# Expert layer of a graph network: the second product in three passes of split parts, and scatters three tiles late

## Chip, cores and metric

The kernel runs on one core of a Trainium2 chip. The metric is the device time of one execution in microseconds (us), the median of several runs. Engines are named as in the profile: PE is TensorE (PEld its weight loads, PEq its sequencer), DVE is VectorE, ACT is ScalarE, POOL is GpSimd, SP is SyncE.

## What is computed

Two graph attention layers and two feed-forward layers with experts on 6250 nodes of 256 features, each added to its input. The change touches the first feed-forward layer, which sends each node to its two best of eight experts:

```python
logits = jnp.einsum('bsd,de->bse', xn, Wr) + br
top_vals, top_idx = jax.lax.top_k(logits, K)          # K = 2 of E = 8
w = jax.nn.softmax(top_vals, axis=-1)
...
h = jax.nn.gelu(jnp.einsum('bsd,dh->bsh', xn, W1[e]) + b1[e], approximate=False)   # 256 -> 512
y_e = jnp.einsum('bsh,hd->bsd', h, W2[e]) + b2[e]                                  # 512 -> 256
y = y + y_e * w_full[..., e, None]
```

## The kernel before

The program is a row of stages with a barrier between them: `begin` (projection of layer 0), `edges` 0, `middle`, `edges` 1, `nodes1`, `ffn1`. `middle` holds four pieces, each engine running its part of them one after the other: `dispatch` (node sums of the first graph layer, norm, logits, and a scatter of every node row to the regions of its two experts in `xs`), `route` (on VectorE, a table of which expert and which rows each tile has), `experts`, and `table1` (sum of the two expert results, norm, projection for the second graph layer, and clears of the accumulator `acc`).

`experts` (from L1991) runs NT = 56 tiles of 256 rows. What each engine does is an order written out by hand; there is no planner. For a tile t, with a buffer of two places (q = t % 2) for nearly everything:

- SyncE loads the rows `xs` (L2035), once the tile two before has been transposed and its destinations copied.
- TensorE, in each step t: transposes of tile t+2 (L2083, 4 matmuls); `up(t+1)`, the first product (L2093): 24 matmuls in float32r (fp32r), where each factor is split into a high part, rounded to fp32r, and the rest, and the three products high x high, high x low and low x high are summed (`PASSES`); `down(t)`, the second product (L2105), in plain float32: 8 matmuls, which the profile lists as 16 records, with the weights `k.w2` addressed by the expert's number in a register.
- VectorE, `scale(t+2)`: destinations to integers in `ex_dest` (L2169, four places), scaling from PSUM (L2174), conversion of the high part (L2178), subtraction for the low part (L2181); then `evict(t)` (L2189), which adds the bias to the second product in PSUM and writes `out`.
- ScalarE, `gelu(t)`: four gelus of 128x256 (L2137), in two pairs, each pair once its half of the first product is done; then `high(t+2)`, the high part of the next W1 (L2127, 128x1024); then `clear(t)`, a piece of the accumulator (L2142).
- GpSimd: bias of the first product (L2062), which waits for the gelus of tile t-2; then the low part of W1 (L2066, a subtraction of 128x1024), which waits for the high part; then `spread(t-2)`, two indirect DMAs (L2048) that scatter the finished rows of tile t-2 to `yab` in DRAM. A spread waits for its eviction and for the landing of the spread before.

`hT`, `out` and `b2` lie in the spare rows of the accumulator; `k.w2` holds the eight experts' second weights in the arena. `b1`, gamma and beta are loaded ahead. In `route`, ScalarE has only the exponential of the softmax (L1941), and VectorE a chain of some 25 small operations (L1951 to L1986); the tables are announced before its last three. In `table1` ScalarE clears 8 partitions of the accumulator's third row in 49 pieces (L829), and VectorE weights and adds the expert results (L693).

The line the change is about:

```python
nc.tensor.matmul(psY[q][:, s, :], hT[:, q, c, s * P:(s + 1) * P],
                 k.w2[:, bass.ds(e, 1), c, :].rearrange("p o n -> p (o n)"), start=(c == 0), stop=(c == KH - 1))
```

## Time and profile before

| | |
|---|---|
| Median of 3 runs | 3510.95 us (3510.47 to 3515.87) |
| The profiled execution | 3519.7 us, its span 3517.9 us |
| TensorE matmul busy | 2985.7 us, 85% of the span |
| VectorE busy | 2643.6 us, 75% |
| ScalarE busy | 2305.9 us, 66% |
| GpSimd busy | 2105.1 us, 60% |
| Instructions | 82425 |

Times in the rows are us from the start of the span, and ns where a mean or a duration is marked so. A share of busy time is an average over stages with different limits. A row of the timeline gives the start, the length from the first to the last end, the engine, line and operation, output and inputs, and how many instructions were merged; in brackets stands how long the engine had been idle, and what ended that. Matmul records overlap: their spacing, not their length, is what one costs.

### The profile page before, as it was taken

Reading aid. Unit: us, or ns where it says so; the run is one execution under the profiler, and the core shown is the slowest. Engines: PE = TensorE matmul, PEld = TensorE weight load, DVE = VectorE, ACT = ScalarE, POOL = GpSimd, SP = SyncE. Lnnn points to the kernel's source line nnn. Section 1 sums busy time; section 2 is a strip of 40 time slices with the busy share of each in tenths; the row PEclk is TensorE's granted clock in tenths of the full one; section 3 lists DMA queues with packets and bytes.
Section 4 is the critical chain, followed back from the end, with each engine's and each line's share of the span. In section 5 each row is a group of like instructions: output and inputs, shape, how many; then the busy total and the mean of one; then the engine's idle time right before and its main releaser. Section 6 shows DMA issues by size and latency. Waiting matters only on the chain. (4 is left out here: it accounts for less than half of the span.)

```text
span 3517.9 us, 82425 instructions
## 1 busy us (share of the span) xinstructions
PE 2985.7 (85%) x22671; PEld 2247.0 (64%) x22671; DVE 2643.6 (75%) x8437; ACT 2305.9 (66%) x8890; POOL 2105.1 (60%) x2224
## 2 busy tenths in 40 slices
PE   6399999999999864899966489999999999864998
PEld 5266666666666553799955266666666666534998
DVE  6389888888888776344455399999999999884777
ACT  3267676677677533344423399999999999863765
POOL 3677777777777246566631677777777777262000
PEclk9699999999999855899988699999999999956999
DMA  7655555555554156322248555555555555252222
GB/s 185 139 143 135 137 142 136 135 143 136 136 142 129 47 190 202 104 79 79 79 141 250 132 150 150 145 147 142 142 147 144 142 142 142 65 159 75 67 69 66
DMA packets 534216, 460.41 MB, mean 131 GB/s; under 512 B 315116, under 2 KB 457058, under 8 KB 533789
## 3 DMA queue, kind: packets, MB, share of 16 engines
q0 software_dynamic: 90400, 250.88, 25.6%
q1 hardware_dynamic: 442429, 204.60, 23.0%
q8 instruction: 172, 2.82, 0.3%
q14 instruction: 255, 2.09, 0.2%
q10 hardware_dynamic: 960, 0.01, 0.0%
HBM read 378.47 MB, written 76.70 MB: 129 GB/s over the span
## 5 line engine op out<-in xcount | busy, mean ns | idle before, releaser
L904 POOL DMA_INDIRECT e1g<-rows,srcE x832 | 811.3, 975 | 264.7 <-issue 244.2
L1185 ACT ACTIVATE e1msg<-e1g,e1wt 128x32 f32<-128x32 f32 x4160 | 913.4, 306 | 83.2 <-PE ps L1198 79.9
L904 POOL DMA_INDIRECT e0g<-rows,srcE x832 | 805.3, 968 | 259.6 <-issue 249.1
L1173 DVE TENSOR_TENSOR acc<-acc,ps 128x384 f32 x1664 | 896.0, 538 | 69.7 <-PE ps L1198 56.4
L1185 ACT ACTIVATE e0msg<-e0g,e0wd 128x64 f32<-128x64 f32 x2704 | 686.6, 334 | 74.7 <-PE ps L1198 60.0
L1197 PE MATMUL ps<-e0onehot,e0msg 128*128 128x128 f32 x3328 | 624.0, 313 | 10.7 <-issue 4.7
L1197 PE MATMUL ps<-e1onehot,e1msg 128*128 128x128 f32 x3328 | 578.5, 297 | 55.6 <-DVE e1msg L1147 52.6
L1197 PEld LDWEIGHTS ps<-e0onehot,e0msg 128*128 128x128 f32 x3328 | 464.3, 202 | 120.1 <-issue 66.3
L1197 PEld LDWEIGHTS ps<-e1onehot,e1msg 128*128 128x128 f32 x3328 | 439.8, 192 | 158.1 <-issue 84.8
L1198 PE MATMUL ps<-e0onehot,e0wt 128*4 128x128 f32 x1664 | 334.3, 284 | 0.0
L1198 PE MATMUL ps<-e1onehot,e1wt 128*8 128x128 f32 x1664 | 326.9, 278 | 0.0
L1144 DVE TENSOR_SCALAR e1onehot<-ps,e1relc 128x128 f32<-128x128 f32 x832 | 281.5, 338 | 0.0
L1144 DVE TENSOR_SCALAR e0onehot<-ps,e0relc 128x128 f32<-128x128 f32 x832 | 280.1, 337 | 0.0
L2137 ACT ACTIVATE acc<-ps,ex_b1s 128x256 f32<-128x256 f32 x224 | 94.0, 471 | 212.1 <-PE ps L2093 212.0
L2105 PE MATMUL ps<-f0w,acc 128*128 x896 | 202.2, 379 | 0.0
L2048 POOL DMA_INDIRECT yab<-acc,ex_dest x112 | 117.7, 1051 | 127.0 <-DVE acc L2189 103.3
L2189 DVE TENSOR_TENSOR acc<-ps,acc 128x512 f32<-128x512 f32 x56 | 38.7, 692 | 204.1 <-PE ps L2105 204.1
L1495 POOL DMA_INDIRECT xs<-n0y,n0rows x98 | 97.3, 993 | 143.1 <-DVE n0rows L1604 79.4
L2105 PEld LDWEIGHTS ps<-f0w,acc 128*128 128x128 f32 x896 | 166.0, 190 | 20.5
L2093 PE MATMUL ps<-ex_xp,ex_w1p 128*128 128x256 f32 x1344 | 176.4, 288 | 3.0 <-DVE ex_xp L2181 1.9
L2093 PEld LDWEIGHTS ps<-ex_xp,ex_w1p 128*128 128x128 f32 x1344 | 166.3, 193 | 4.4 <-DVE ex_xp L2181 2.3
L1198 PEld LDWEIGHTS ps<-e1onehot,e1wt 128*8 128x8 f32 x1664 | 89.9, 96 | 100.9 <-issue 1.6
(349 smaller groups left out, 4775.7 us busy)
## 6 DMA issues: line engine op xcount, KB each, us to landing
e0relrow<-rel_rows SPq DMA_DIRECT2D x52, 512.0 KB
e1relrow<-rel_rows SPq DMA_DIRECT2D x52, 512.0 KB
ex_xs<-xs SPq DMA_DIRECT2D x56, 257.0 KB, 2.8
e0g<-rows,srcE POOLq DMA_INDIRECT x832
e0edw<-edst SPq DMA_DIRECT2D x832, 3.0 KB
e1g<-rows,srcE POOLq DMA_INDIRECT x832
e1edw<-edst SPq DMA_DIRECT2D x832, 6.0 KB
t_ya<-yab SPq DMA_DIRECT2D x24, 512.0 KB, 6.7
```

What stands on the lines that cost most here:

```text
L904: nc.gpsimd.indirect_dma_start(g[:, u, j, :], None, k.rows, bass.IndirectOffsetOnAxis(ap=row, axis=0),).then_inc(S(f"gathered{u}"), 16)
L1144: nc.vector.tensor_scalar(onehot[:, j % NSLOT, :], psI, relc[:, u, j:j + 1], None, ALU.is_equal).then_inc(S("onehot"), 1)
L1173: nc.vector.tensor_tensor(window, window, aggr[j % NSLOT], ALU.add).then_inc(S("added"), 1)
L1185: last = nc.scalar.activation(msg[:, j % NSLOT, h * DH:(h + 1) * DH], g[:, u, j, h * DH:(h + 1) * DH], ACT.Copy, scale=weight(u, j)[:, h, :])
L1197: nc.tensor.matmul(aggr[q][:, s, :], msg[:, q, s * P:(s + 1) * P], onehot[:, q, :], start=True, stop=True)
L1198: nc.tensor.matmul(aggr[q][0:H, KD, :], hj(wt[:, u, :])[:, :, j], onehot[:, q, :], start=True, stop=True).then_inc(S("summed"), 1)
L1495: nc.gpsimd.indirect_dma_start(k.xs, bass.IndirectOffsetOnAxis(ap=rows[0:n, uy, b, j:j + 1].bitcast(U32), axis=0), y[0:n, uy, b, j, :], No ...
L2048: nc.gpsimd.indirect_dma_start(k.yab, bass.IndirectOffsetOnAxis(ap=dest[:, t % 4, s:s + 1].bitcast(U32), axis=0), out[:, t % 2, s, :], Non ...
L2093: last = nc.tensor.matmul(psH[q][c], w1p[:, q, v, h, c * P:(c + 1) * P], xp[:, q, w, h, :], start=(h == 0 and m == 0), stop=(h == KD - 1 a ...
L2105: last = nc.tensor.matmul(psY[q][:, s, :], hT[:, q, c, s * P:(s + 1) * P], k.w2[:, bass.ds(e, 1), c, :].rearrange("p o n -> p (o n)"), sta ...
L2137: last = nc.scalar.activation(hT[:, q, c, :], psH[q][c], ACT.Gelu, bias=b1s[:, q, c:c + 1])
L2189: nc.vector.tensor_tensor(out[:, q, :, :], psY[q], b2[:, bass.ds(e, 1), :].to_broadcast([P, SUB, D]), ALU.add).then_inc(S("evicted"), 1)
```

## The change

The second product is done as the first one is: `w2p` holds a high and a low part of all eight experts' W2 in fp32r, made once in `route` (ScalarE copies, VectorE subtracts) in the place of the accumulator; `hp` holds the high and low part of the hidden units, made for each tile (ScalarE copies each half of the gelus, VectorE subtracts in a new step `split_h`, ahead of `scale`); `down` runs 24 matmuls in three passes. `hT`, `hp` and `out` move to where `k.w2` lay, so ScalarE's first step in `experts` waits for the last of the weight splits. The clears in `experts` go, and those of `table1` cover the whole accumulator. GpSimd scatters a tile three tiles late instead of two, and the destinations have eight places instead of four.

```diff
@@ -71,6 +71,8 @@
 NT = (2 * N + E * (ROWS_OF_TILE - 1)) // ROWS_OF_TILE
 MOST = -(-N // ROWS_OF_TILE)
 REGION = (MOST + 1) * ROWS_OF_TILE
+DEST_RING = 8
+SPREAD_LAG = 3
 
 
 PASSES = ((0, 0), (0, 1), (1, 0))
@@ -150,7 +152,9 @@
     with k.root:
         k.ps = k.root.enter_context(nc.psum_tensor("ps", [P, 8, 512], F32))
 
-        k.acc = k.sb("acc", [P, 3, PADN])
+        k.acc_at = -(-(SBUF_END - k.nc.sbuf_bytes_remaining) // 32) * 32
+        k.sb("acc_arena", [P, 3 * PADN + 8])
+        k.acc = k.nc.alloc_sbuf_tensor_at("acc", [P, 3, PADN], F32, offset=k.acc_at)
         k.ident = k.sb("ident", [P, P])
         k.iota = k.sb("iota", [P, P])
         k.iota_b = k.sb("iota_b", [P, P], BF16)
@@ -190,6 +194,7 @@
                 k.sb("arena", [P, (AT_END - 4 * 5 * TILES) // 4])
                 k.w1 = k.at("f0w1", AT_W1, [P, E, KD, HID])
                 k.w2 = k.at("f0w2", AT_W2, [P, E, KH, D])
+                k.w2p = k.nc.alloc_sbuf_tensor_at("f0w2p", [P, E, KH, 2, D], F32R, offset=k.acc_at)
                 k.share = k.sb("share", [P, NB, 2])
                 k.best = k.sb("best", [P, NB, 2])
                 k.run = k.sb("run", [P, 1, E])
@@ -826,7 +831,7 @@
         def clear(m):
             cols = slice(m * CLEAR, min(PADN, (m + 1) * CLEAR))
             if cols.start < PADN:
-                nc.scalar.copy(k.acc[0:H, KD, cols], k.zero[0:H, :].to_broadcast([H, cols.stop - cols.start])).then_inc(S("cleared"), 1)
+                nc.scalar.copy(k.acc[:, :, cols], k.zero[:, :].rearrange("p (h n) -> p h n", h=1).to_broadcast([P, 3, cols.stop - cols.start])).then_inc(S("cleared"), 1)
 
         root(0)
         root(1)
@@ -1937,8 +1942,13 @@
         sp.wait_ge(S("blanks"), 16 * E)
 
     def scalar(act):
-        act.wait_ge(S("gap"), 1)
-        nc.scalar.activation(e2[:, :, :], gap[:, :, :], ACT.Exp).then_inc(S("e2"), 1)
+        act.wait_ge(k.sem("n0_w"), 32 * E)
+        act.wait_ge(k.sem("n0_turned_in"), NB)
+        for e in range(E):
+            nc.scalar.copy(k.w2p[:, e, :, 0, :], k.w2[:, e, :, :]).then_inc(S("w2_high"), 1)
+            if e == 0:
+                act.wait_ge(S("gap"), 1)
+                nc.scalar.activation(e2[:, :, :], gap[:, :, :], ACT.Exp).then_inc(S("e2"), 1)
 
     def vector(dve):
         chain = [0]
@@ -1984,6 +1994,10 @@
         link(nc.vector.tensor_scalar(den[:, :, :], e2[:, :, :], 1.0, None, ALU.add))
         link(nc.vector.reciprocal(k.share[:, :, 0:1], den[:, :, :]))
         link(nc.vector.tensor_tensor(k.share[:, :, 1:2], k.share[:, :, 0:1], e2[:, :, :], ALU.mult))
+        for e in range(E):
+            dve.wait_ge(S("w2_high"), e + 1)
+            dve.sem_inc(S("pause"), 1)
+            nc.vector.tensor_tensor(k.w2p[:, e, :, 1, :], k.w2[:, e, :, :], k.w2p[:, e, :, 0, :], ALU.subtract).then_inc(S("w2_low"), 1)
 
     return sync, scalar, vector, landed
 
@@ -1992,20 +2006,19 @@
 
     nc, a = k.nc, k.a
     S = lambda name: k.sem(f"ex_{name}")
-    spare = k.acc[:, KD, :]
-    PIECE = -(-PADN // NT)
     b1 = k.sb("ex_b1", [P, E, KH])
-    b2 = view(spare, 0, E, D)
+    b2 = view(k.acc[:, KD, :], 2 * E * KH * D - KD * PADN, E, D)
     gamma = k.sb("ex_gamma", [P, KD])
     beta = k.sb("ex_beta", [P, KD])
     xs = k.sb("ex_xs", [P, 2, SUB, D + 1])
-    dest = k.sb("ex_dest", [P, 4, SUB], I32)
+    dest = k.sb("ex_dest", [P, DEST_RING, SUB], I32)
     w1p = k.at("ex_w1p", AT_NODES, [P, 2, 2, KD, HID], F32R)
     b1s = k.sb("ex_b1s", [P, 2, KH])
     xT = k.at("ex_xT", AT_NODES + 16 * KD * HID, [P, 2, KD, ROWS_OF_TILE])
-    hT = view(spare, E * D + 2 * SUB * D, 2, KH, ROWS_OF_TILE)
+    hT = k.at("ex_hT", AT_W2, [P, 2, KH, ROWS_OF_TILE])
+    hp = k.at("ex_hp", AT_W2 + 8 * KH * ROWS_OF_TILE, [P, 2, 2, KH, ROWS_OF_TILE], F32R)
     xp = k.at("ex_xp", AT_XP, [P, 2, 2, KD, ROWS_OF_TILE], F32R)
-    out = view(spare, E * D, 2, SUB, D)
+    out = k.at("ex_out", AT_W2 + 24 * KH * ROWS_OF_TILE, [P, 2, SUB, D])
     ps = k.ps
     psX = [ps[:, q, 0:KD * ROWS_OF_TILE].rearrange("p (h n) -> p h n", h=KD) for q in range(2)]
     psH = [[ps[:, 2 + 2 * q + c // 2, (c % 2) * ROWS_OF_TILE:(c % 2 + 1) * ROWS_OF_TILE] for c in range(KH)] for q in range(2)]
@@ -2046,7 +2059,7 @@
             pool.sem_inc(S("pause"), 1)
             for s in range(SUB):
                 nc.gpsimd.indirect_dma_start(
-                    k.yab, bass.IndirectOffsetOnAxis(ap=dest[:, t % 4, s:s + 1].bitcast(U32), axis=0),
+                    k.yab, bass.IndirectOffsetOnAxis(ap=dest[:, t % DEST_RING, s:s + 1].bitcast(U32), axis=0),
                     out[:, t % 2, s, :], None).then_inc(S(f"stored{t % 2}"), 16)
 
         pool.wait_ge(S("b1"), 16)
@@ -2057,16 +2070,16 @@
             if t % 4 == 0:
                 which = expert_of(ENGINE.Pool, t)
             if t >= 2:
-                pool.wait_ge(S("gelu"), t - 1)
+                pool.wait_ge(S("gelu"), 2 * t - 2)
                 pool.sem_inc(S("pause"), 1)
             nc.gpsimd.tensor_copy(b1s[:, q, :], b1[:, bass.ds(which[t % 4], 1), :].rearrange("p o c -> p (o c)")).then_inc(S("b1s"), 1)
             pool.wait_ge(S("w1_high"), t + 1)
             pool.sem_inc(S("pause"), 1)
             mine = k.w1[:, bass.ds(which[t % 4], 1), :, :].rearrange("p o h n -> p (o h) n")
             nc.gpsimd.tensor_tensor(w1p[:, q, 1, :, :], mine, w1p[:, q, 0, :, :], ALU.subtract).then_inc(S("w1p"), 1)
-            if t >= 2:
-                spread(t - 2)
-        for t in range(NT - 2, NT):
+            if t >= SPREAD_LAG:
+                spread(t - SPREAD_LAG)
+        for t in range(NT - SPREAD_LAG, NT):
             spread(t)
 
     def landed(sp):
@@ -2097,13 +2110,15 @@
 
         def down(t, e):
             q = t % 2
-            pe.wait_ge(S("gelu"), t + 1)
+            pe.wait_ge(S("hp"), 2 * t + 2)
             if t >= 2:
                 pe.wait_ge(S("evicted"), t - 1)
             for s in range(SUB):
                 for c in range(KH):
-                    last = nc.tensor.matmul(psY[q][:, s, :], hT[:, q, c, s * P:(s + 1) * P],
-                                            k.w2[:, bass.ds(e, 1), c, :].rearrange("p o n -> p (o n)"), start=(c == 0), stop=(c == KH - 1))
+                    for m, (v, w) in enumerate(PASSES):
+                        last = nc.tensor.matmul(psY[q][:, s, :], hp[:, q, v, c, s * P:(s + 1) * P],
+                                                k.w2p[:, bass.ds(e, 1), c, w, :].rearrange("p o d -> p (o d)"),
+                                                start=(c == 0 and m == 0), stop=(c == KH - 1 and m == 2))
             last.then_inc(S("down"), 1)
 
         pe.wait_ge(k.sem("rt_tables"), 1)
@@ -2135,17 +2150,18 @@
                 if c % 2 == 0:
                     act.wait_ge(S("up"), 2 * t + 1 + c // 2)
                 last = nc.scalar.activation(hT[:, q, c, :], psH[q][c], ACT.Gelu, bias=b1s[:, q, c:c + 1])
-            last.then_inc(S("gelu"), 1)
-
-        def clear(t):
-            cols = slice(t * PIECE, min(PADN, (t + 1) * PIECE))
-            nc.scalar.copy(k.acc[:, 0:KD, cols], k.zero[:, :].rearrange("p (h n) -> p h n", h=1).to_broadcast([P, KD, cols.stop - cols.start])).then_inc(S("cleared"), 1)
+                if c % 2:
+                    last.then_inc(S("gelu"), 1)
+                    act.wait_ge(S("gelu"), 2 * t + 1 + c // 2)
+                    act.sem_inc(S("pause"), 1)
+                    nc.scalar.copy(hp[:, q, 0, c - 1:c + 1, :], hT[:, q, c - 1:c + 1, :]).then_inc(S("h_high"), 1)
 
         act.wait_ge(k.sem("rt_tables"), 1)
         act.wait_ge(k.sem("n0_w"), 32 * E)
         act.wait_ge(k.sem("n0_turned_in"), NB)
         act.wait_ge(k.sem("n0_y"), NB)
         k.rows_kept(act)
+        act.wait_ge(k.sem("rt_w2_low"), E)
         which = expert_of(ENGINE.Activation, 0)
         high(0, which[0])
         high(1, which[1])
@@ -2155,7 +2171,6 @@
                 if (t + 2) % 4 == 0:
                     which = expert_of(ENGINE.Activation, t + 2)
                 high(t + 2, which[(t + 2) % 4])
-            clear(t)
 
     def vector(dve):
         dve.wait_ge(S("norm"), 32)
@@ -2163,10 +2178,10 @@
         def scale(t):
             q = t % 2
             dve.wait_ge(S("turned"), t + 1)
-            if t >= 4:
-                dve.wait_ge(S(f"stored{q}"), 16 * SUB * (t // 2 - 1))
+            if t >= DEST_RING:
+                dve.wait_ge(S(f"stored{q}"), 16 * SUB * ((t - DEST_RING) // 2 + 1))
             dve.sem_inc(S("pause"), 1)
-            nc.vector.tensor_copy(dest[:, t % 4, :], xs[:, q, :, D]).then_inc(S("dest"), 1)
+            nc.vector.tensor_copy(dest[:, t % DEST_RING, :], xs[:, q, :, D]).then_inc(S("dest"), 1)
             if t >= 2:
                 dve.wait_ge(S("up"), 2 * t - 2)
                 dve.sem_inc(S("pause"), 1)
@@ -2188,12 +2203,23 @@
             dve.sem_inc(S("pause"), 1)
             nc.vector.tensor_tensor(out[:, q, :, :], psY[q], b2[:, bass.ds(e, 1), :].to_broadcast([P, SUB, D]), ALU.add).then_inc(S("evicted"), 1)
 
+        def split_h(t):
+            q = t % 2
+            if t >= 2:
+                dve.wait_ge(S("down"), t - 1)
+            for n in range(2):
+                dve.wait_ge(S("h_high"), 2 * t + n + 1)
+                dve.sem_inc(S("pause"), 1)
+                part = slice(2 * n, 2 * n + 2)
+                nc.vector.tensor_tensor(hp[:, q, 1, part, :], hT[:, q, part, :], hp[:, q, 0, part, :], ALU.subtract).then_inc(S("hp"), 1)
+
         scale(0)
         scale(1)
         dve.wait_ge(S("b2"), 16 * E)
         for t in range(NT):
             if t % 4 == 0:
                 which = expert_of(ENGINE.DVE, t)
+            split_h(t)
             if t + 2 < NT:
                 scale(t + 2)
             evict(t, which[t % 4])
```

## Rows read from the trace of the kernel before

**Rows 1.** The chain of waits by engine, 1421 to 1810 us: total, times, longest

```profile
ACT acc L2137 <- PE ps L2093: 212.0, 110, 4.2
```

**Rows 2.** Timeline of one tile of the experts: start, length, engine, line, operation

```profile
1603.81 0.60 PE L2083 MATMUL ps<-ident,ex_xs 128*128 128x128 f32 x4
...
1604.16 3.11 PE L2093 MATMUL ps<-ex_xp,ex_w1p 128*128 128x256 f32 x24
1604.26 0.69 DVE L2189 TENSOR_TENSOR acc<-ps,acc 128x512 f32<-128x512 f32 x1 [3.68 <-PE ps L2105]
...
1605.77 1.01 POOL L2048 DMA_INDIRECT yab<-acc,ex_dest  x1 [1.84 <-DVE acc L2189]
1605.96 0.84 ACT L2137 ACTIVATE acc<-ps,ex_b1s 128x256 f32<-128x256 f32 x2 [3.35 <-PE ps L2093]
1606.07 0.43 DVE L2178 CAST ex_xp<-ex_xT 128x512 fp32r<-128x512 f32 x1
...
1607.11 3.61 PE L2105 MATMUL ps<-f0w,acc 128*128 x16
1607.31 0.84 ACT L2137 ACTIVATE acc<-ps,ex_b1s 128x256 f32<-128x256 f32 x2 [0.52 <-PE ps L2093]
...
1608.33 2.35 POOL L2066 TENSOR_TENSOR ex_w1p<-f0w,ex_w1p 128x1024 fp32r<-128x1024 f32 x1
...
1610.56 0.60 PE L2083 MATMUL ps<-ident,ex_xs 128*128 128x128 f32 x4
```

**Rows 3.** Timeline of the last stage, second products and splits

```profile
3302.72 1.55 ACT L2411 ACTIVATE f1hT<-ps,f1b 128x250 f32<-128x250 f32 x4
...
3303.48 5.83 PE L2391 MATMUL ps<-f1w2p,f1hp 128*125 128x256 f32 x48
...
3304.39 1.03 ACT L2415 CAST f1hp<-f1hT 128x1000 fp32r<-128x1000 f32 x1
...
3305.56 1.20 DVE L2461 TENSOR_TENSOR f1hp<-f1hT,f1hp 128x1000 fp32r<-128x1000 f32 x1 [0.39 <-ACT f1hp L2415]
```

**Rows 4.** Groups by line and shape, 1421 to 1810 us: busy us, mean ns | idle

```profile
L2127 ACT CAST ex_w1p<-f0w 128x1024 fp32r x54 | 56.4, 1044 | 0.0
```

**Rows 5.** Timeline of the first tile, VectorE and GpSimd

```profile
1428.51 0.43 DVE L2178 CAST ex_xp<-ex_xT 128x512 fp32r<-128x512 f32 x1
1428.52 2.66 POOL L2066 TENSOR_TENSOR ex_w1p<-f0w,ex_w1p 128x1024 fp32r<-128x1024 f32 x1 [0.76 <-ACT ex_w1p L2127]
...
1429.08 2.65 DVE L2181 TENSOR_TENSOR ex_xp<-ex_xT,ex_xp 128x512 fp32r<-128x512 f32 x1
```

**Rows 6.** Timeline of the node stage, VectorE and GpSimd

```profile
3120.11 0.95 POOL L1781 TENSOR_TENSOR ysum<-ysum,n1y 128x256 f32<-128x256 f32 x1
...
3120.84 0.36 DVE L1803 TENSOR_TENSOR n1msg<-ps,n1rd 128x256 f32<-128x256 f32 x1
```

**Rows 7.** Timeline of the head of the experts stage

```profile
1394.53 0.24 ACT L1941 ACTIVATE rt_e<-rt_gap 128x49 f32<-128x49 f32 x1 [5.79 <-DVE rt_gap L1954]
...
1402.93 0.21 DVE L1986 TENSOR_TENSOR share<-share,rt_e 128x49 f32<-128x49 f32 x1
...
1406.27 1.55 POOL L1495 DMA_INDIRECT xs<-n0y,n0rows  x1 [0.30 <-issue]
...
1414.02 0.99 SPq L2035 DMA_DIRECT2D ex_xs<-xs  x2
...
1418.42 0.17 DVE L2169 CAST ex_dest<-ex_xs 128x2 int32<-128x2 f32 x1 [15.28 <-PE ps L2083]
...
1420.95 5.20 PEld L2093 LDWEIGHTS ps<-ex_xp,ex_w1p 128*128 128x128 f32 x24 [2.33 <-DVE ex_xp L2181]
```

**Rows 8.** Timeline of the end of the experts stage, the last scatter

```profile
1806.53 0.97 POOL L2048 DMA_INDIRECT yab<-acc,ex_dest  x1 [2.79 <-DMA yab<-acc,ex_dest]
```

**Rows 9.** The clears of the next stage, and its densest stretch

```profile
L829 ACT COPY acc<-zero x49: 261/294/296, 1835.2 to 1936.8; 8x131 f32<-8x131 f32 x48, 8x90 f32<-8x90 f32 x1
...
1935.19 0.39 ACT L824 COPY t_tb<-ps 128x272 f32<-128x272 f32 x1 [0.30 <-PE ps L772]
```

## The prediction, on record before the result was known

> **What bounds the kernel now.** The change lies in one stage, the experts of the first feed-forward layer, which runs from about 1421 to 1804 us of a span of 3517.9. I read the waits of that stretch first: ScalarE spends 212.0 us waiting for TensorE's first product [rows 1], so TensorE leads there. Then the timeline of one tile in the middle [rows 2], with zero at the start of its transposes (1603.81): the first product starts at 0.35, the second at 3.30, the next tile's transposes at 6.75. The reader should see that nothing idles on TensorE, that a tile costs 6.75 us (0.35 + 2.95 + 3.45; 56 of them make 378), and that each second product takes two matmul records in plain float32 (16 records) where the first has 24 records in fp32r.
>
> **The second product.** Removed: 16 float32 records, 3.45 us. Added: 24 fp32r records of 128x128 by 256 columns. The first product has that shape and takes 2.95 us for 24 [rows 2]; the last stage runs second products just like the new ones, 48 records within 5.83 us, 0.12 us each, so 2.85 to 2.9 [rows 3]. I take 2.90. If TensorE stayed the bound, a tile would cost 0.35 + 2.95 + 2.90 = 6.20, 0.55 less. The addresses taken from a register grow from four to eight a tile; I cost them at nothing, since TensorE's queue runs ahead during the first product. That cover is gone if the queue is held by a semaphore: bounds 0 and 4 x 0.12 = 0.5 us a tile, an estimate of one record's place lost for each added address; I take 0.
>
> **ScalarE, a tile.** Gone: one clearing of the accumulator. New: two copies of 512 elements. A copy costs 0.29 us for 131 elements [rows 9] and 1.04 for 1024 [rows 4], 0.84 ns an element between, so 0.61. A copy waits for its own gelu, 0.12 us after it ends (3302.72 + 1.55 to 3304.39) [rows 3], and the next instruction starts some 0.10 before it ends. The first gelu pair starts at 2.15 as now (1605.96) and ends at 2.99; copy 3.11; second pair 3.62 to 4.46 (now 3.50 to 4.34); copy from 4.58; the high part of the next W1 from 5.09 to 6.13. ScalarE has slack until 8.3, so nothing of this is on the path by itself. It matters because GpSimd's subtraction follows it.
>
> **GpSimd and VectorE share something.** Now GpSimd's order is: scatter tile t-2, which waits for its eviction, then the 2.35 us subtraction. It stands at 4.52 to 6.87 of the tile, where VectorE has nothing to do [rows 2]. The one time it met a VectorE subtraction with both inputs in SBUF, in the first tile, that one took 2.65 us instead of 0.69: it began at 1429.08, GpSimd's had begun at 1428.52, and it ended 0.55 after GpSimd's end at 1431.18 [rows 5]. GpSimd in turn took 2.66 there instead of 2.35, behind VectorE's conversion. In the node stage VectorE, reading PSUM, takes 0.36 inside a GpSimd addition and isn't held [rows 6]. So I take it that the two exclude each other for whole instructions, in order of arrival, and that the eviction, which reads PSUM, is free of it.
>
> **Where the two meet after the change.** With the scatter three tiles late, GpSimd no longer waits for an eviction ahead of the subtraction; it waits for ScalarE's high part. That ends at 6.13; the hand-over costs about 0.2 (ScalarE to VectorE takes 0.14 in the last stage, 3305.42 to 3305.56 [rows 3]); the subtraction runs from 6.33 to 8.68. VectorE, in its new order, evicts tile t when the second product ends, at 6.45 to 7.05 or so, and then begins splitting the hidden units of the next tile. These two subtractions of 512 (0.69 each, next start 0.08 earlier) read SBUF twice, so they stand behind GpSimd: the first ends at 8.68 + 0.55 = 9.23, the second at 9.85, and the second product can start at 9.90.
>
> That product is wanted one tile later, at P + 3.30, if P is the length of this tile. So the next tile takes max(3.30, 9.90 - P) + 2.90. After a tile of 6.20 comes 3.70 + 2.90 = 6.60; after 6.60 comes 6.20. Any pair sums to 9.90 + 2.90 = 12.80, a mean of 6.40. The gain is 0.35 a tile, not 0.55, and over the 54 intervals from the first to the last but one second product 54 x 0.35 = 18.9 us.
>
> The rest of VectorE's tile fits: from the second split at 9.85 the destination copy, two scalings (1.06), the conversion (0.15 + 0.43) and the x split (0.14 + 0.69) end at 12.3, that is 5.9 in the next tile; the next GpSimd subtraction starts there at 6.33, an eviction at 6.45. The x split is begun at 5.2, so 1.1 us ahead of the subtraction. GpSimd's own load is 0.2 + 2.35 + two issues of 1.01 and the 0.3 between them, 4.9 of 6.4 us. The scatters now lie beside the splits. A VectorE conversion inside such an issue left it at 1.01 (1605.77 and 1606.07 [rows 2]), so I cost this at nothing; with 0.3 us each GpSimd would still have 0.9 us left, and eight places for destinations keep VectorE from waiting for a scatter. The Trainium skill ("SBUF — State Buffer", section "SBUF: two separate sides") has a rule against this: while VectorE runs a copy between two places of SBUF in its two-port mode, GpSimd can't write the descriptors of its own DMAs, and one of about 620 ns took about 3100. By that rule the sum here would turn into rival E; the issue at 1605.77 with a conversion inside it doesn't bear it out.
>
> **Head.** Eight copies of 1024 on ScalarE: all but the first behind the exponential, at 1394.8 + 7 x 0.94, done by 1401.4, before VectorE comes at 1403.1 [rows 7]. Then eight VectorE subtractions of 1024: 1.22 each by the 1.20 for 1000 [rows 3], 0.08 overlapping, 9.2 us from 1403.1 to 1412.4. VectorE idles 15.28 us there until 1418.42, so they are covered. ScalarE's first high part then starts at 1412.5, GpSimd's first subtraction ends at 1416.2, and the first product wants it at 1420.95: 4.7 us of cover left. What isn't covered: GpSimd's last three sends (the last one from 1406.27) run beside these subtractions, and the first load (1414.02) waits for their landing. Bounds: 0 and 3 x 1.22 = 3.7; I take 1.0, since the conversion row above shows nothing.
>
> **Tail and next stage.** The last second product waits for a split that follows the eviction before it, with no first product to cover it; but the last scatter starts only when the one before has landed (2.79 us idle until 1806.53 [rows 8]), so this changes nothing (0; -1 to +1). The clears of the next stage go from 8x131 to 128x393, 0.29 to 0.51: 49 x 0.22 = 10.8 us on ScalarE, which waits 0.3 us for TensorE in each block even where that stage is at its densest [rows 9]. I take +0.3; bounds 0 and 10.8, the latter if none were covered.
>
> **Sum.** -18.9 + 1.0 + 0.3 = -17.6. The profiled execution took 3519.7 us (span 3517.9), 8.75 above the median of three, 3510.95; against its own time the sum gives 3502.1, against the median 3493.3. I predict 3493.
>
> **Rivals.**
> A. The two never meet for long, TensorE stays the bound: 54 x 0.55 = 29.7, so 3510.95 - 29.7 + 1.3 = 3483. For: the phase shifts freely. Against: the end of the subtraction is tied to ScalarE. 0.22.
> B. They meet longer: every hand-over 0.1 to 0.2 us slower raises the pair's sum by as much; with 13.2 a pair the mean is 6.60, the gain 8.1, the time 3504. 0.14.
> C. Slower: GpSimd's subtraction starts ahead of VectorE's x split instead of behind it. Then the split ends at 8.68 + 0.55, and the next first product, wanted at 6.75, stalls 2.5 us. It decides once VectorE's chain is 1.1 us late or ScalarE's that much early; once in every four tiles would be 14 x 2.5 = 35, so 3493 + 35 - 7 (no wait of the other kind in those tiles) = 3521. For: a register load of VectorE and of ScalarE falls in every fourth tile. Against: 1.1 us is much. 0.07.
> D. The second product gets little cheaper than it was, as its addresses from registers hold the queue: 0.4 of the 0.55 goes (near the upper bound above), the hold of the splits is then covered, the gain is 54 x 0.15 = 8.1, the time 3504. 0.05.
> E. Slower by another way: each of the four VectorE operations a tile that shut GpSimd out (three subtractions, one conversion) holds an issue or the subtraction for its own length, 3 x 0.69 + 0.43 = 2.5: 4.9 + 2.5 = 7.4 us a tile on GpSimd, 0.65 over 6.75, so 3511 + 54 x 0.65 = 3546. It decides once more than 1.5 us a tile are lost. Against: 1605.77. 0.02.
> The forecast itself 0.50.
>
> **Numbers.** A measurement of this kernel tells 0.2%, 7 us, from no change. Forecast and A are faster, B and D lie on the line between faster and the same (half of each, the odd 0.01 to faster), C and E are slower: 0.50 + 0.22 + 0.09 = 0.81 faster, 0.10 same, 0.09 slower. The range leaves out C and the far ends: 3480 (A with a head of nothing and 2.85 a product) to 3508.
>
> **What would show it.** Spacing of the evictions near 6.40 with long and short tiles in turn; the first h split near 2 us where the second has 0.69; GpSimd's subtraction across the eviction; the second product waiting for VectorE about 0.4 us in every other tile; 24 records in 2.9 us. An even 6.2 makes A right; x splits of over 2 us make C right. Wrong altogether: new records over 0.14 us apart, or the first product later than 1424.

## The result and the profile after

The changed kernel takes 3506.86 us (median of 17 runs, 3502.58 to 3511.95) where the kernel before takes 3515.47 beside it (17 runs): ratio 0.9978, 95% interval 0.9971 to 0.9985. It is faster, by 8.6 us, less than half of the 17.6 forecast. Put on the 3510.95 from which the forecast was made, the ratio gives 3503.2, ten above 3493.

The profiled executions have spans of 3503.8 and 3517.9 us, 14.1 apart. Of this, 4.8 lies ahead of `route` (its first row stands at 1389.32 instead of 1394.09) and 1.1 behind `table1`, in parts that the change leaves alone. The rest, worked out from the starts of single rows in both traces:

| us | before | after | difference |
|---|---|---|---|
| `route` begins, to the first product of the first tile | 26.86 | 27.54 | +0.68 |
| to the first eviction | 12.70 | 11.99 | -0.71 |
| 54 intervals between evictions | 366.34 | 353.87 | -12.47 |
| eviction of tile 54, to the issue of the last scatter | 7.81 | 10.84 | +3.03 |
| to the first sum of `table1` | 8.19 | 8.10 | -0.09 |
| to its last row | 122.37 | 123.59 | +1.22 |

The timeline of the same stretch as [rows 2], two tiles, after the change:

```profile
1599.31 2.40 POOL L2079 TENSOR_TENSOR ex_w1p<-f0w,ex_w1p 128x1024 fp32r<-128x1024 f32 x1 [0.88 <-ACT ex_w1p L2142]
...
1599.73 0.60 PE L2096 MATMUL ps<-ident,ex_xs 128*128 128x128 f32 x4
...
1600.08 3.12 PE L2106 MATMUL ps<-ex_xp,ex_w1p 128*128 128x256 f32 x24
...
1600.78 2.08 DVE L2214 TENSOR_TENSOR ex_hp<-ex_hT,ex_hp 128x512 fp32r<-128x512 f32 x2
...
1603.04 3.09 PE L2119 MATMUL ps<-f0w2p,ex_hp 128*128 x24
...
1604.84 1.04 ACT L2142 CAST ex_w1p<-f0w 128x1024 fp32r x1
...
1605.97 0.60 PE L2096 MATMUL ps<-ident,ex_xs 128*128 128x128 f32 x4
1606.14 2.39 POOL L2079 TENSOR_TENSOR ex_w1p<-f0w,ex_w1p 128x1024 fp32r<-128x1024 f32 x1 [1.48 <-ACT ex_w1p L2142]
...
1606.33 3.11 PE L2106 MATMUL ps<-ex_xp,ex_w1p 128*128 128x256 f32 x24
1606.41 0.69 DVE L2204 TENSOR_TENSOR ex_out<-ps,acc 128x512 f32<-128x512 f32 x1 [0.95 <-PE ps L2119]
1607.02 2.66 DVE L2214 TENSOR_TENSOR ex_hp<-ex_hT,ex_hp 128x512 fp32r<-128x512 f32 x2
...
1608.70 1.27 POOL L2061 DMA_INDIRECT yab<-ex_out,ex_dest  x1 [0.16 <-issue]
...
1609.83 3.14 PE L2119 MATMUL ps<-f0w2p,ex_hp 128*128 x24 [0.40 <-DVE ex_hp L2214]
...
1612.81 0.38 PE L2096 MATMUL ps<-ident,ex_xs 128*128 128x128 f32 x2
```

The eviction at 1606.41 goes through in 0.69 inside GpSimd's subtraction (1606.14 to 1608.53), and the pair of h splits behind it takes 2.66 us where a free pair takes 1.28. The second product then starts at 1609.83, 3.50 after its first product; the one before it started 2.96 after. So here a short tile (6.24 from turn to turn, that is from one tile's transposes to the next tile's) and a long one (6.84) alternate, as forecast. They don't do so everywhere: from 1508 to 1567 us nine intervals between evictions in a row are nearly even, 6.51 to 6.56, and each second product starts about 3.2 after its first. The meeting is there, and it is longer than forecast.

Groups of the same stage (1421 to 1800), and its waits (1425 to 1790):

```profile
L2119 PE MATMUL ps<-f0w2p,ex_hp 128*128 x1344 | 177.1, 288 | 12.1 <-DVE ex_hp L2214 11.3
...
L2214 DVE TENSOR_TENSOR ex_hp<-ex_hT,ex_hp 128x512 fp32r<-128x512 f32 x112 | 129.6, 1195 | 4.5 <-ACT ex_hp L2157 4.5
L2079 POOL TENSOR_TENSOR ex_w1p<-f0w,ex_w1p 128x1024 fp32r<-128x1024 f32 x54 | 129.5, 2399 | 57.8 <-ACT ex_w1p L2142 57.5 <-issue 0.2
L2061 POOL DMA_INDIRECT yab<-ex_out,ex_dest x112 | 124.3, 1110 | 43.9 <-issue 23.1 <-DMA yab<-ex_out,ex_dest 15.4 <-DVE ex_out L2204 3.6
```
```profile
ACT ex_hT L2152 <- PE ps L2106: 137.9, 54, 3.3
POOL ex_w1p L2079 <- ACT ex_w1p L2142: 57.5, 52, 1.5
...
PE ps L2119 <- DVE ex_hp L2214: 11.3, 25, 2.3
```

The h splits have a mean of 1195 ns where one takes 680 to 690 by itself. GpSimd now waits for ScalarE's high part (57.5 us) and hardly for an eviction. The list has 25 waits of TensorE for the split; 2.3 of the 11.3 us are one wait, the last.

The end of the stage, to be laid beside [rows 8]:

```profile
1779.59 2.05 SPq L647 DMA_DIRECT2D t_x<-x  x4
...
1782.71 0.69 DVE L2204 TENSOR_TENSOR ex_out<-ps,acc 128x512 f32<-128x512 f32 x1 [3.87 <-PE ps L2119]
1783.32 1.28 DVE L2214 TENSOR_TENSOR ex_hp<-ex_hT,ex_hp 128x512 fp32r<-128x512 f32 x2
...
1784.75 4.63 PE L2119 MATMUL ps<-f0w2p,ex_hp 128*128 x24 [2.31 <-DVE ex_hp L2214]
1787.84 0.97 POOL L2061 DMA_INDIRECT yab<-ex_out,ex_dest  x1 [6.87 <-DMA yab<-ex_out,ex_dest]
...
1789.65 0.69 DVE L2204 TENSOR_TENSOR ex_out<-ps,acc 128x512 f32<-128x512 f32 x1 [5.05 <-PE ps L2119]
...
1793.56 0.97 POOL L2061 DMA_INDIRECT yab<-ex_out,ex_dest  x1 [0.30 <-issue]
```

The last product waits 2.31 us for its split and then takes 4.63 us, and the scatter of tile 54 waits 6.87 us for the landing of the one before. The stretch view shows that TensorE's granted clock, 1.00 (2.4 GHz) just before, is down in that last product, whose later records run at about half of it (0.54 from 1786.2 to 1789.4):

```profile
1779.00:1782.00 3.00, 3.00 (x27) 3.00 (x26) 0.00 (x0) 2.76 (x6) 1.67 (x2) 1.00 0.54 168
1784.00:1790.00 6.00, 4.63 (x24) 4.43 (x24) 0.95 (x3) 0.00 (x0) 1.86 (x2) 0.72 0.74 260
```

(columns: the stretch, its length, busy time of PE, PEld, DVE, ACT and POOL, granted clock, DMA share, GB/s).

The head, with GpSimd's last sends, beside [rows 7] (there the last two took 1.56 and 1.55 us, with nothing on VectorE beside them):

```profile
1398.37 0.97 POOL L1500 DMA_INDIRECT xs<-n0y,n0rows  x1 [0.30 <-issue]
1398.47 9.17 DVE L2000 TENSOR_TENSOR f0w2p<-f0w,f0w2p 128x1024 fp32r<-128x1024 f32 x8 [0.18 <-DVE share L1996]
1399.65 2.62 POOL L1500 DMA_INDIRECT xs<-n0y,n0rows  x1 [0.30 <-issue]
1402.58 1.95 POOL L1500 DMA_INDIRECT xs<-n0y,n0rows  x1 [0.30 <-issue]
```

### The profile page after: what moved, and what is told of

Read it like the earlier page. It is cut to its first block and busy times, and to the rows that moved or that the text cites. A ratio compares the mean times of both kernels' runs of the same rounds, so it can differ in the third digit from the quotient of the medians.

```text
span 3503.8 us, 83962 instructions
## 1 busy us (share of the span) xinstructions
PE 2959.9 (84%) x23119; PEld 2244.7 (64%) x23119; DVE 2782.4 (79%) x8557; ACT 2373.7 (68%) x8954; POOL 2120.9 (61%) x2224
## 5 line engine op out<-in xcount | busy, mean ns | idle before, releaser
L2119 PE MATMUL ps<-f0w2p,ex_hp 128*128 x1344 | 177.1, 288 | 12.1 <-DVE ex_hp L2214 11.3
L2152 ACT ACTIVATE ex_hT<-ps,ex_b1s 128x256 f32<-128x256 f32 x224 | 93.5, 468 | 137.9 <-PE ps L2106 137.9
L2119 PEld LDWEIGHTS ps<-f0w2p,ex_hp 128*128 128x128 f32 x1344 | 166.4, 192 | 19.7 <-issue 18.9
L2079 POOL TENSOR_TENSOR ex_w1p<-f0w,ex_w1p 128x1024 fp32r<-128x1024 f32 x56 | 134.2, 2397 | 62.1 <-ACT ex_w1p L2142 61.8
L2406 PE MATMUL ps<-f1xp,f1w1p 128*128 128x250 f32 x1200 | 146.9, 282 | 6.6 <-DVE f1xp L2481 6.5
```

The lines of the kernel that those rows point to most:

```text
L2079: nc.gpsimd.tensor_tensor(w1p[:, q, 1, :, :], mine, w1p[:, q, 0, :, :], ALU.subtract).then_inc(S("w1p"), 1)
L2119: last = nc.tensor.matmul(psY[q][:, s, :], hp[:, q, v, c, s * P:(s + 1) * P], k.w2p[:, bass.ds(e, 1), c, w, :].rearrange("p o d -> p (o d) ...
L2406: last = nc.tensor.matmul(psH[j][c], w1p[:, v, j, h, c * P:(c + 1) * P], xp[:, q, w, h, :], start=(h == 0 and m == 0), stop=(h == KD - 1 a ...
```

## The experiments

All timed kernels in one table. "Tile" is the mean interval between evictions 4 to 52, "product" the time from the second product's start to the next turn, "split" the mean of the first of a tile's two h splits, "last" the interval between the last two evictions, "scatter" the time from eviction 54 to the last issue; all from the profiled execution. The time of "before" is that of the kernel before beside it.

| kernel | tile | product | split | last | scatter | us, before | ratio (interval) |
|---|---|---|---|---|---|---|---|
| before | 6.77 | 3.45 | none | 3.45 | 7.81 | | |
| after | 6.56 | 2.975 | 1.75 | 6.94 | 10.84 | 3506.86, 3515.47 | 0.9978 (0.9971 to 0.9985) |
| e1, small low part | 6.19 | 2.883 | 0.68 | 6.95 | 9.73 | 3484.05, 3516.67 | one run |
| e2, scatter two late | 6.64 | 2.883 | 0.70 | 6.94 | 9.72 | 3512.75, 3516.67 | 0.9988 (0.9979 to 0.9997) |
| e3, split a tile ahead | 6.19 | 2.883 | 0.68 | 2.97 | 9.14 | 3487.73, 3516.67 | 0.9909 (0.9895 to 0.9922) |
| e5, fixed addresses | 6.51 | 2.947 | 1.80 | 5.36 | 9.27 | 3498.32, 3515.26 | one run |
| e6, before, three late | 6.75 | 3.45 | none | 3.46 | 8.46 | 3517.57, 3515.26 | 1.0003 (0.9993 to 1.0013) |
| e7, low part in two | 6.58 | 2.982 | 1.00 | 5.44 | 9.26 | 3508.5, 3515.26 | one run |
| e8, last split ahead | 6.57 | 2.943 | 1.75 | 4.92 | 11.18 | 3510.91, 3515.26 | one run |
| e9, late x loads | 6.56 | 2.955 | 1.75 | 6.93 | 9.71 | 3519.98, 3526.09 | one run |
| e10, ahead, two late | 6.93 | 2.884 | 0.69 | 2.97 | 9.52 | 3535.81, 3526.09 | 1.0023 (1.0013 to 1.0032) |
| e11, ahead, late x | 6.20 | 2.885 | 0.68 | 2.96 | 7.24 | 3503.89, 3526.09 | 0.9924 (0.9904 to 0.9944) |

**e1: is it GpSimd's subtraction that holds the split?** From tile 2 on, the low part of W1 is made for 4 of 512 columns only (the rest stays what it was two tiles before, so its output is not the layer's).

```diff
+            n = HID if t < 2 else 4
-            nc.gpsimd.tensor_tensor(w1p[:, q, 1, :, :], mine, w1p[:, q, 0, :, :], ALU.subtract)
+            nc.gpsimd.tensor_tensor(w1p[:, q, 1, :, 0:n], mine, w1p[:, q, 0, :, 0:n], ALU.subtract)
```

> From tile 2 on GpSimd subtracts only 4 of 512 columns of each half of W1 (the low part is left stale, that part of the computation is left out); all waits stay. Theory hold (VectorE's splits stand behind GpSimd's 2.4 us subtraction): the splits take 0.69 us each, the second product never waits, and a tile costs 0.35 + 2.95 + 2.98 = 6.28 us instead of 6.56, with no alternation; over 54 tiles 15 us less than the changed kernel. Rival ScalarE (its two new copies set the pace): the mean stays at 6.56. Rival addresses (the registers of the new product hold TensorE's queue): stays at 6.56.

Measured: a tile of 6.19 throughout, the h splits back to their own length, no wait ahead of the product but one at the end. The tile is 0.09 below the 6.28 expected, as the product takes 2.883 and not the 2.98 of the changed kernel. Its group, same stage:

```profile
L2215 DVE TENSOR_TENSOR ex_hp<-ex_hT,ex_hp 128x512 fp32r<-128x512 f32 x112 | 72.0, 683 | 4.5 <-ACT ex_hp L2158 4.5
```

Without the meeting TensorE alone sets the tile (0.354 + 2.951 + 2.883). The meeting costs 353.87 - 333.85 = 20.0 us over the 54 intervals, 0.37 a tile.

**e2: the late scatter taken back alone.**

```diff
-SPREAD_LAG = 3
+SPREAD_LAG = 2
```

> The changed kernel with the scatter two tiles late again (destinations still eight). GpSimd then waits for an eviction ahead of the subtraction, which moves from the tile's edge to about 4.2 to 6.6 us. Theory hold: the h splits are free (0.69 us each) and the x split, begun about 4.0, either goes first (tile of 6.3 us) or stands behind the subtraction and delays the next first product by 0.6 (6.9 us); a mean of 6.3 to 6.6, and the wait before the second product is gone. Rivals ScalarE and addresses: nothing moves, 6.56 and the same waits.

Measured: the splits are free (0.70), since GpSimd's subtraction stands early in the tile again, behind the scatter; but the first product now waits for that subtraction, as its waits show (1425 to 1785):

```profile
POOL yab L2061 <- DVE ex_out L2204: 64.4, 47, 2.6
...
PE ps L2106 <- POOL ex_w1p L2079: 11.2, 38, 1.3
```

The time from the turn to the first product grows from 0.354 to 0.838 us, and the 54 intervals to 359.40. The tile of 6.64 lies just above the 6.3 to 6.6 expected, and the delay is another one: the first product waits for the subtraction itself, not for an x split behind it. With the split of h where the change puts it, the lag of three is worth 5.5 us in the loop; the ratios point the same way (0.9978 against 0.9988), though their intervals overlap.

**e3: the split a tile ahead.** VectorE splits h of tile t+1 behind the scaling of t+2 and ahead of the eviction of t, so before GpSimd's subtraction begins.

```diff
+        split_h(0)
         for t in range(NT):
...
-            split_h(t)
             if t + 2 < NT:
                 scale(t + 2)
+            if t + 1 < NT:
+                split_h(t + 1)
             evict(t, which[t % 4])
```

> The changed kernel with VectorE splitting the hidden units of tile t+1 behind scale(t+2) and ahead of evict(t), instead of behind it. ScalarE's halves are there 3.7 and 5.1 us into the tile, GpSimd's subtraction runs from 6.4 to 8.8. Theory hold: the splits end by about 5.9, the second product no longer waits, a tile costs 6.28 us; the conversion of x stands behind GpSimd instead (about 0.6 us), which has slack. 15 us less than the changed kernel, and some 2 more at the last tile, which no longer waits for a split: about 23 to 27 us below the kernel before, ratio 0.993. Rivals ScalarE and addresses: 6.5 and a ratio of 0.998.

Measured: ratio 0.9909, faster than both kernels. The timeline of one tile:

```profile
1605.35 2.40 POOL L2079 TENSOR_TENSOR ex_w1p<-f0w,ex_w1p 128x1024 fp32r<-128x1024 f32 x1 [0.82 <-ACT ex_w1p L2142]
...
1606.17 1.60 DVE L2184 CAST ex_dest<-ex_xs 128x2 int32<-128x2 f32 x1
1607.28 0.84 ACT L2152 ACTIVATE ex_hT<-ps,ex_b1s 128x256 f32<-128x256 f32 x2 [2.19 <-PE ps L2106]
1607.69 0.98 DVE L2189 TENSOR_SCALAR ex_xT<-ps,ex_gamma,ex_beta 128x256 f32<-128x256 f32 x2
...
1610.00 1.29 DVE L2214 TENSOR_TENSOR ex_hp<-ex_hT,ex_hp 128x512 fp32r<-128x512 f32 x2
...
1611.54 2.39 POOL L2079 TENSOR_TENSOR ex_w1p<-f0w,ex_w1p 128x1024 fp32r<-128x1024 f32 x1 [0.81 <-ACT ex_w1p L2142]
```

GpSimd's subtraction still holds VectorE, but what it holds is the copy of two destinations (1.60 us for what takes 0.15), and nobody waits for that. The splits, 1610.00 to 1611.29, end only 0.25 us before the next subtraction begins (0.23 on average), so the margin is thin. The loop is 22.6 us shorter than after (15 were expected), and the last interval 2.97. Some of this is given back at the start: from the first product to the first eviction it takes 15.41 us instead of 11.99.

**e4 and e5: what the addresses from registers cost.** The second product takes the weights of expert t % 8 by constant address, so most tiles use another expert's weights.

```diff
-                                                k.w2p[:, bass.ds(e, 1), c, w, :].rearrange("p o d -> p (o d)"),
+                                                k.w2p[:, t % E, c, w, :],
```

> The kernel with fixed experts again, as in its first execution TensorE was slower from the first stage to the last. Theory hold: the second product costs 2.88 us when it isn't held (as with the small subtraction), a held one a little more, and the mean tile stays at 6.50 to 6.56. Rival addresses: 6.2 to 6.3.

In the first run of this kernel (e4) TensorE was slow in every stage, also where nothing was edited (span 6652.6 us), so it tells nothing. The second has a tile of 6.512, 0.05 below after (6.561; e8 and e9, with after's loop, have 6.566 and 6.560). Where the split has held the queue, the product starts 0.06 us after it instead of 0.14. Its own length is the same: a held product takes 2.98 on average in both kernels, and one that was never held 2.883 (e1, e3), the 0.10 between them lying from its first record to its second (0.22 instead of 0.12). The means of 2.947 and 2.975 differ by how many products feel the hold; e8 and e9, with addresses from registers, have 2.943 and 2.955. So by these traces the addresses cost 0.05 a tile, where the bounds were 0 and 0.5.

**e6: the late scatter in the kernel before, alone.** `SPREAD_LAG = 3` and `DEST_RING = 8` as in the change's diff, nothing else.

> The kernel before with the other half of the change alone: scatter three tiles late, eight places for destinations, second product as it was. Theory hold: GpSimd's subtraction moves from 4.5 to about 5.5 to 7.9 us of a tile of 6.75, that is over the next eviction, which reads PSUM and isn't held, and ends before VectorE's conversion at 2.3; so a tile stays at 6.75 and the ratio at 1.000 (0.999 to 1.001). If the late scatter by itself costs or gives something, the tile moves by over 0.05 us.

Measured: 1.0003, a tile of 6.75. With the float32 product on TensorE, GpSimd's place doesn't matter in the even part of the loop. At its edges it does a little: the 54 intervals come to 364.28 instead of 366.34, because before has three slow ones near the start (6.99, 7.57, 7.37) that are gone, the first eviction comes 11.99 after the first product instead of 12.70, and the last scatter 0.65 later.

**e7: the low part of W1 in two instructions**, each of half the columns, to see who goes first when both wait.

```diff
+            for h in range(KD):
+                mine = k.w1[:, bass.ds(which[t % 4], 1), h:h + 1, :].rearrange("p o h n -> p (o h) n")
+                last = nc.gpsimd.tensor_tensor(w1p[:, q, 1, h:h + 1, :], mine, w1p[:, q, 0, h:h + 1, :], ALU.subtract)
```

> The changed kernel with GpSimd's subtraction as two of 512 elements. If the two engines take turns in order of arrival, the first h split goes between the pieces (from 7.65), the second stands behind the second piece until 9.45 and ends at 10.0 as now: a tile of 6.5 to 6.6. If VectorE keeps its place until both its splits are done, they end at 8.9, before they are wanted at 9.5: a tile of 6.2 to 6.3.

Measured, one tile:

```profile
1603.33 3.02 POOL L2080 TENSOR_TENSOR ex_w1p<-f0w,ex_w1p 128x512 fp32r<-128x512 f32 x2 [0.40 <-ACT ex_w1p L2144]
1603.91 0.69 DVE L2206 TENSOR_TENSOR ex_out<-ps,acc 128x512 f32<-128x512 f32 x1 [1.17 <-PE ps L2121]
1604.52 2.38 DVE L2216 TENSOR_TENSOR ex_hp<-ex_hT,ex_hp 128x512 fp32r<-128x512 f32 x2
```

The first split now waits for one piece (mean 1.00), the second for the other (1.46), and the two pieces take 3.02 where two of 1.2 would take 2.4. The engines take turns; cutting the instruction only shares the hold out, and the tile (6.58) is not shorter.

**e8: only the last tile's split ahead**, for the wait of 2.31 us at the end.

```diff
-            split_h(t)
+            if t < NT - 1:
+                split_h(t)
...
+            if t == NT - 2:
+                split_h(NT - 1)
```

> The changed kernel, in which VectorE splits the hidden units of the last tile alone ahead of the eviction before it. The alternation stays (mean 6.56); the last interval between evictions falls from 6.94 to 2.97 us, as the last product follows at once and at full clock. From the eviction of tile 54 to the last scatter issue: 10.84 us in the changed kernel, 7.81 before. If the landing of the scatter of tile 54 and not the last product sets this, it stays at 9 to 10; if the product does, it falls to 7.8.

The product no longer waits: its 24 records follow tile 54's at once. But the last eviction does, for its place in `out`, so the last interval is 4.92 instead of the 2.97 expected. The last scatter is issued no earlier (11.18, above both values expected):

```profile
1792.24 0.69 DVE L2204 TENSOR_TENSOR ex_out<-ps,acc 128x512 f32<-128x512 f32 x1 [4.23 <-DMA yab<-ex_out,ex_dest]
1792.78 0.97 POOL L2061 DMA_INDIRECT yab<-ex_out,ex_dest  x1 [6.70 <-DMA yab<-ex_out,ex_dest]
```

So two things set the end, a late landing and a late eviction, and this takes away one.

**e9: the loads of x behind the last tiles' landing**, the other one. SyncE's loads at 1779.59 in the rows of the end stand just ahead of the scatter that lands late.

```diff
-            table_first_x(sp)
             tile_landed(sp)
+            table_first_x(sp)
```

> The changed kernel, with SyncE issuing the first loads of x for the table stage after the last tile's landing instead of after the one before it. Theory (the late landing of tile 53's scatter, 6.87 us waited for by the last scatter, comes of those loads standing ahead of its descriptors in the DMA engines): the time from the last eviction to the last scatter's issue falls from 10.84 us to between 8.5 and 9.7, the last turn interval stays near 6.94, and the table stage starts its sums later by what the x loads need, so the whole time is within 3 us of the changed kernel's. Rival (the landing is late for itself, because three scatters are close together at the end): the scatter still waits near 6.9 us and 10.84 stays.

Measured:

```profile
1791.27 0.97 POOL L2061 DMA_INDIRECT yab<-ex_out,ex_dest  x1 [0.30 <-issue]
1795.16 0.69 DVE L2204 TENSOR_TENSOR ex_out<-ps,acc 128x512 f32<-128x512 f32 x1 [5.04 <-PE ps L2119]
...
1796.67 0.97 POOL L2061 DMA_INDIRECT yab<-ex_out,ex_dest  x1 [4.43 <-DVE ex_out L2204]
```

The wait of 6.87 us for the landing is gone, so it came from the loads of x. How long such a wait is hangs on where they fall: in e1 and e5, with these loads as in the change, it is 5.16 and 5.29. The last scatter now waits for its eviction alone, and the time is 9.71. So of the +3.03, 1.13 goes with the landing and 1.90 stays with the late eviction. As a version it isn't worth having: the sums of `table1` start 14.45 us behind the last issue instead of 8.10, because the loads of `yab`, for which the profile has them wait, now come behind the four of x.

**e10: split ahead, scatter two tiles late.** The edits of e3 and e2 together.

> The changed kernel with h of the next tile split one tile ahead, and the scatter two tiles late again. Theory (the lag is what lets the turn run ahead of GpSimd's queue, so both parts of the change are needed): the scatter, held behind the subtraction of low, holds the turn, and the tile is a loop of eviction 0.7, scatter 0.8 to 1.3, bias and turn 0.5, subtraction 2.4 and the splits beside it, between 6.4 and 7.0 us instead of the 6.19 of the split ahead alone; ratio to before 0.994 to 1.003. Rival (with the split out of the way, TensorE's own time sets the tile and the lag is worth nothing): 6.19 us flat, ratio near 0.991.

Measured: 1.0023, slower than the kernel before, 6.93 a tile. The loop can be read off the timeline:

```profile
1626.28 0.68 DVE L2204 TENSOR_TENSOR ex_out<-ps,acc 128x512 f32<-128x512 f32 x1
...
1627.77 1.01 POOL L2061 DMA_INDIRECT yab<-ex_out,ex_dest  x1 [1.98 <-DVE ex_out L2204]
...
1630.19 0.20 POOL L2075 COPY ex_b1s<-ex_b 128x4 f32 x1
1630.34 2.39 POOL L2079 TENSOR_TENSOR ex_w1p<-f0w,ex_w1p 128x1024 fp32r<-128x1024 f32 x1
...
1630.93 2.36 DVE L2214 TENSOR_TENSOR ex_hp<-ex_hT,ex_hp 128x512 fp32r<-128x512 f32 x1 [0.80 <-ACT ex_hp L2157]
...
1632.88 1.79 PE L2106 MATMUL ps<-ex_xp,ex_w1p 128*128 128x256 f32 x13 [0.50 <-POOL ex_w1p L2079]
1633.21 0.68 DVE L2204 TENSOR_TENSOR ex_out<-ps,acc 128x512 f32<-128x512 f32 x1
```

The eviction, 1.49 to the scatter, 2.42 for two issues, 0.15, the subtraction of 2.39, and behind it the held second split, 0.48 to the next eviction: 6.93. With the split ahead, the eviction stands behind the hold, and the scatter behind the eviction. The split ahead is worth -22.6 us in the loop at three tiles late (353.87 to 331.28) and +15.5 at two tiles late (359.40 to 374.92).

**e11: split ahead and late loads of x.** The edits of e3 and e9 together.

> h of the next tile split one tile ahead, and the first loads of x for the table stage issued after the last tile's landing. Theory (loads of x delay the landing of the last scatters): from the last eviction to the last scatter's issue 9.1 us falls to 8 or less, and the sums start at the same moment or up to 2 us later, so the ratio to before is 0.990 to 0.992, the same as with the split ahead alone within what can be measured. Rival (the x loads were wanted early): the table stage starts 3 us or more later and the ratio is 0.992 or above.

Measured: the last issue comes 1.9 us sooner than in e3 (7.24), the sums start 14.52 behind it instead of 8.13, so 4.5 us later in all. The interval, 0.9904 to 0.9944, covers e3's ratio; what the trace shows is a loss, in favour of the rival. e3 remains the best.

## Why the prediction was wrong in size, step by step

**The fp32r product, 3.45 to 2.90**: right where nothing holds it (2.883 in e1 and e3), and TensorE's own tile of 6.20 too (6.19). In the changed kernel it is 2.975, as a product that its split has held loses 0.10 between its first record and its second, with either kind of address (e5).

**ScalarE's chain**: the timeline has it to 0.02: gelus at 2.16 of the tile, the high part from 5.11 to 6.15.

**The hold of the h splits**: right in kind. This is the step that failed in size, "the second product can start at 9.90". The subtraction starts 0.26 after the high part ends instead of 0.20 (6.41), lasts 2.39 instead of 2.35 (8.80), the splits end at 9.95 instead of 9.85, and the product starts at 10.10, since a queue held by the split needs 0.14 where 0.05 was reckoned. With 2.975 for the product the pair is 13.08 instead of 12.80, the mean 6.54 instead of 6.40; 6.55 came out (353.87 / 54). Four terms of 0.04 to 0.10 did it (hand-over, subtraction, start of the product, its length), all of one sign, and a pair adds them up; that is nearer to rival B (13.2 a pair) than to the forecast. It makes the loop 8.3 us longer than forecast. The gain is 12.5 instead of 18.9, only 6.4 short, because the loop before was 366.34 and not 54 x 6.75 = 364.5; those 1.8 us are luck, as they come of the slow first intervals that the late scatter alone removes (e6).

**The tail at nothing**: wrong, +3.03. The forecast saw the product wait for its split and let the landing of the scatter hide it. But the product then ran 1.5 us longer, at the lower clock after its wait of 2.31 (4.63 against 3.12 in e7), so that the last eviction came 3.49 later than it used to (6.94 against 3.45); its scatter could then start no sooner than 8.44 behind eviction 54, later than the 6.54 at which the landing used to release it. The loads of x delayed that landing too, to 9.57. e9 parts the two, 1.90 and 1.13. The lower clock doesn't follow the wait each time. It is there in after, e1, e2 and e9 (waits of 2.31, products of 4.61 to 4.64). In e5 and e7 the product waited 2.23 and 2.31 us and then took 3.14 and 3.12 at a granted clock of 1.00, and the time to the last issue is 9.27 and 9.26. So about 1.6 of the 3.03 hangs on a fall of the clock that the same wait doesn't always bring; what decides it, these runs don't show.

**The head**: +0.68 against +1.0. e6, whose head is that of before, has 25.64 instead of 26.86, so one trace against one doesn't size this term to better than 1 us. The -0.71 to the first eviction is no gain of the new product: e6 has the same 11.99.

**The issues**: "I cost this at nothing" was 0.26 short for one issue in two: beside an h split the first takes 1.27 instead of 1.01. Beside the weights' splits the last two sends took 2.62 and 1.95 where they took 1.56 and 1.55 before. The x conversion in turn takes 0.65 instead of 0.43 beside the second issue, off the path. The forecast took a conversion's row for all operations of VectorE, and its rival E stretched the rule for copies to three subtractions. The Trainium skill ("SBUF — State Buffer", section "Who interferes with whom") says that a VectorE instruction with two inputs in SBUF contends with a GpSimd instruction that reads SBUF, and infers that it leaves the writing of descriptors alone. The two sends, with nothing but such subtractions beside them, were 1.06 and 0.40 us longer, which speaks against the inference; in e3 the second issue (1609.22, 0.97 us) lies across an x split and an h split and is no longer than usual, which speaks for it. A lengthening of 0.26, and not of a whole split of 0.69, doesn't make rival E. GpSimd kept slack (57.5 us of waiting for ScalarE), so the lengthened issues cost the tile nothing.

**The clears in the next stage**: +1.22 to the last row against +0.3. That this is the clears' is not shown: with the same clears `table1` takes 121.77 in e3 and 122.41 in e2, and with the old ones 122.37 before and 122.93 in e6.

**The rivals**: A fell on the meeting, which e1 shows to cost 0.37 a tile. B came near in its size. C did not happen: the x split has its 0.69 throughout. D's price is 0.05 instead of 0.4. Sum of the steps: +0.68 - 0.71 - 12.47 + 3.03 - 0.09 + 1.22 = -8.3, of which the loop's 6.4 too little and the tail's 3.0 too much explain the distance to -17.6.

## What to carry to other kernels

Where two engines exclude each other, write down for each instruction that is held who waits for it, and move a consumer to the far side of the hold: one place in VectorE's order (e3) was worth more than the whole change (about 20 us by the medians, against 8.6). When a loop alternates, a rounding of 0.05 at each hand-over is multiplied by its hand-overs, so take them from rows of the same kind, a held queue from a held queue. And an edit that is worth nothing alone (the late scatter, e6) or harmful in other company (the split ahead, e10 against e2) may still be needed: try such parts together as well as one at a time.

## What the runs showed of the hardware that was not expected

A VectorE copy of two elements a partition, from SBUF to SBUF, is held by GpSimd's subtraction like a large one: 1.60 us instead of 0.15, ending with the subtraction at 1607.75 (e3). The holds go by turns: two GpSimd pieces of half the size were each interleaved with one split (e7). After an idle time of 2.31 us TensorE's product took 4.63 us, at a granted clock of 0.72 over the stretch of 1784 to 1790 us, where the one before it took 3.04 at 1.00. After an idle time of 2.31 in e7 too the same product took 3.12:

```profile
1789.08 3.12 PE L2121 MATMUL ps<-f0w2p,ex_hp 128*128 x24 [2.31 <-DVE ex_hp L2216]
```

Four loads of x, 512 KB each, made one scatter's landing late enough for a wait of 6.87 us; put behind it, they made that wait vanish (e9), and the last issue came 1.9 us sooner in e11 than in e3.
